# Scores and exponentials of a key tile in halves, over three PSUM banks in turn

## The chip, the cores and the metric

The kernel runs on one core of a Trainium2 chip. The time is device microseconds of one execution; the median of three runs of the kernel before is 517.49 us (517.35 to 517.85). A core has TensorE (matmuls, which first load weights and then stream columns), VectorE, ScalarE, GpSimd and SyncE (which issues transfers). Each engine works through its own queue in order and waits on semaphores. Matmul results go to PSUM, eight banks of 512 float32 columns on 128 partitions.

## The reference

A gated cross-attention block (16 batches, 56 queries each, 1500 context keys, 16 heads of 8) followed by a small mixture of experts:

```
q = layernorm(x) @ qw.T + qb;  k = ctx @ kw.T + kb;  v = ctx @ vw.T + vb
scores = (q * DH**-0.5) . k   per head;  masked entries -1e9
attn = softmax(scores) @ v @ ow.T + ob
x = x + tanh(g_xattn) * attn
x = x + tanh(g_ffn) * ffn(layernorm(x))     # 8 experts, top 2, and a shared one
```

Softmax is computed with the exact maximum of each query's row. The experts' part is not touched by the change.

## The kernel before

One unit of work is a batch k. While batch k's probabilities are made, the same pass also does part of the next batches: it computes maxima of batch k+1, values of k+1 and keys of k+2. A unit is a loop over j = 0..11, the twelve tiles of 128 keys (the last has 92). The orders are written out by hand for each engine (pe_unit, act_unit, dve_unit).

TensorE, in tile j: key matmuls for j = 0, 1, 2 (`pe_k`, L317); score matmuls of the next batch at slots given by the table `S_ORDER` (`pe_score`, L384), 24 a batch, two banks of `ring` in turn, each read by one maximum on VectorE (L607); then the transposed scores of this batch (`pe_scores_t`, L405): eight matmuls of 112 columns, one for each pair of heads, into `st`; value matmuls for j = 4, 5, 6 (`pe_v`, L355); and at every odd j the probability-value matmuls of the tiles j-3 and j-2 (`pe_pv`, L424; eight float32 matmuls a tile, which the profile counts as 16). At the unit's end the row of maxima is turned (L392) and copied by ScalarE into the queries of the next batch (L520).

ScalarE, in tile j: a key copy for j = 0, 1, 2 (L499), then the exponential of tile j (`act_exp`, L531), then a value copy for j = 4, 5, 6 (L511, L513).

`st` is two tiles by two banks: tile j writes banks 2(j % 2) and 2(j % 2) + 1, four pairs of heads (448 columns) in each. `st_made` is raised once a tile, after the eighth matmul; ScalarE then reads both banks in one instruction of 896 columns into `probs[j % 4]` and raises `exps_done`. Tile j of TensorE waits for `exps_done` of tile j-2, the last reader of its two banks. An exponential of tile j also waits for `pv_done` of tile j-4, the last reader of its `probs` buffer. VectorE reads the finished `pv` bank in tile 1 (`dve_norm`, L625 to L629), between two maxima. Batch 14 makes no keys, batch 15 neither keys, values nor scores of a next batch, but has matmuls of the second half of the kernel in its slots (L755, L763).

Of the kernel before, what the change touches and what calls it, by code (L numbers as in the profile page):

```python
# [7 lines left out]
ACT = mybir.ActivationFunctionType  # L8
# [6 lines left out]
B, S, D, H = 16, 56, 128, 16  # L15
# [3 lines left out]
KT = 12  # L19
KLAST = NK - (KT - 1) * P  # L20
PAIRS = H // 2
QW = 2 * S
HQ = H * S
# [4 lines left out]
QSPLIT = ONEROW - MROW  # L28
NR = S + 1
ROWS = MROW + NR  # L30
NCH = 3
CH = 512
NB = 3
# [47 lines left out]
def flamingo_kernel(nc, d, out):  # L81

    with ExitStack() as ctx:
# [84 lines left out]

        ring = ctx.enter_context(nc.psum_tensor("ring", [P, 3, 512], F32))
        st = ctx.enter_context(nc.psum_tensor("st", [P, 2, 2, 512], F32))  # L170
        pv = ctx.enter_context(nc.psum_tensor("pv", [P, 512], F32))
        pv_own = pv[:, 0:HG * S].rearrange("p (i q) -> p i q", i=HG)
        pv_last = pv[:, HG * S:(HG + 1) * S]
# [59 lines left out]
        def known(k, below):  # L233

            return isinstance(k, int) and k < below
# [34 lines left out]
        def sp_place_mask(sp, b):  # L270

            k, u, t = b
            w = buf(b, 2)
            sp.wait_ge(s["mask_ready"], k + 3)
            sp.wait_ge(s["mask_abs_done"], k + 3)
            if has(k, 3):
                sp_load_mask(sp, k + 3)
            if not known(k, 1):
                sp.wait_ge(s["st_made"], KT * k)
            for h in range(2):  # L280
                sp.dma_start(keys[MROW:P, w, :, h * HK:(h + 1) * HK],
                             mask_add[MROW * h:MROW * (h + 1), :].unsqueeze(1)
                             .to_broadcast([MROW, PAIRS, HK])).then_inc(mask_placed[w], 16)
# [109 lines left out]
                                      neg_max[:, p:p + 1], ident_h[:, :], start=True, stop=True)  # L393
            mm.then_inc(s["max_turned"], 1)

        def pe_scores_t(pe, b, j):

            k, u, t = b
            m = tile_keys(j)
            if j == 0:  # L400
                pe.wait_ge(s["max_copied"], k + 1)
            if j >= 2 or not known(k, 1):
                pe.wait_ge(s["exps_done"], KT * k + j - 1)
            for p in range(PAIRS):
                mm = nc.tensor.matmul(st[0:m, j % 2, p // 4, QW * (p % 4):QW * (p % 4 + 1)],  # L405
                                      keys[0:ROWS, u, p, j * P:j * P + m],
                                      qrs[0:ROWS, u, p, :, :].rearrange("r h q -> r (h q)"),
                                      start=True, stop=True)
            mm.then_inc(s["st_made"], 1)

        def pe_pv(pe, b, j):

            k, u, t = b
            m = tile_keys(j)
            pe.wait_ge(s["exps_done"], KT * k + j + 1)
            if j == 0:
                pe.wait_ge(s["v_stored"], NCH * (k + 1))
                if not known(k, 1):
                    pe.wait_ge(s["pv_read"], 2 * k)
            first = [(g, 0) for g in range(CG)] + [(g, 1) for g in range(CG)]  # L420
            for g, last in first if j == 0 else PV_ORDER:
                rows = slice(CW * g, CW * (g + 1))
                h, n = (WIDE + g, 1) if last else (HG * g, HG)
                mm = nc.tensor.matmul(pv[rows, last * HG * S:last * HG * S + n * S],  # L424
                                      v_ext[0:m, u, j, VW * h:VW * h + CW],
                                      probs[0:m, j % 4, S * h:S * (h + n)],
                                      start=(j == 0 and not last), stop=(j == KT - 1), skip_group_check=True)
            mm.then_inc(s["pv_done"], 1)
# [35 lines left out]
        def pe_unit(pe, b):  # L464
            k, u, t = b
            for j in range(KT):
                if j in K_STEPS:
                    if has(k, 2) and not (known(k, 0) and j == 0):
                        pe_k(pe, b, K_STEPS.index(j))
                    pe_slot(pe, b, j, 0)  # L470
                if has(k, 0):
                    pe_scores_t(pe, b, j)
                pe_slot(pe, b, j, 1)
                if k >= B - 2:
                    pe_ready_tiles(pe, k, j)
                if j == ANY_STEP and has(k, 2):
                    pe_any(pe, b)
                if j == ATTN_STEP and has(k, -1):
                    pe_attn(pe, b)
                if j in V_STEPS:  # L480
                    if has(k, 1):
                        pe_v(pe, b, V_STEPS.index(j), 0)
                    pe_slot(pe, b, j, 2)
                    if has(k, 1):
                        pe_v(pe, b, V_STEPS.index(j), 1)
                pe_slot(pe, b, j, 3)
                pe_pv_pair(pe, b, j)
                pe_slot(pe, b, j, 4)
                if j == TURN_STEP and has(k, 1):
                    pe_max_row(pe, b)  # L490
# [30 lines left out]
                                 .rearrange("r (x p) h q -> r x (p h q)", x=2),  # L521
                                 ring[ONEROW:ONEROW + 1, 0:2, 0:4 * QW], ACT.Copy).then_inc(s["max_copied"], 1)

        def act_exp(act, b, j):

            k, u, t = b
            m = tile_keys(j)
            act.wait_ge(s["st_made"], KT * k + j + 1)
            if j >= 4 or not known(k, 1):
                act.wait_ge(s["pv_done"], KT * k + j - 3)  # L530
            nc.scalar.activation(probs[0:m, j % 4, :].rearrange("p (h c) -> p h c", h=2),  # L531
                                 st[0:m, j % 2, :, 0:HQ // 2], ACT.Exp).then_inc(s["exps_done"], 1)

        def act_copy_mask(act, i, p0, p1, copied):

# [6 lines left out]
        def act_unit(act, b):  # L542
            k, u, t = b
            for j in range(KT):
                if j in K_STEPS and has(k, 2):
                    act_k(act, b, K_STEPS.index(j))
                if has(k, 0):
                    act_exp(act, b, j)
                if j in V_STEPS and has(k, 1):
                    act_v(act, b, V_STEPS.index(j))  # L550
                if known(k, 0) and j in COPY_STEPS:
                    act.wait_ge(s["mask_ready"], 2)
                    act_copy_mask(act, 1, *COPY_STEPS[j], s["second_copied"])
                if j == TURN_STEP and has(k, 1):
                    act_max_row(act, b)
# [136 lines left out]
        def pool_queries(pool, b):  # L692

            k, u, t = b
            pool.wait_ge(s["any_done"], k + 3)
            if not known(k, 1):
                pool.wait_ge(s["st_made"], KT * k)
            nc.gpsimd.tensor_tensor(qrs[0:ROWS, buf(b, 2), :, :, :],
                                    queries[:, :, k + 2:k + 3, :].to_broadcast([ROWS, PAIRS, 2, S]),
                                    any_key[0:ROWS, :, :].unsqueeze(1).to_broadcast([ROWS, PAIRS, 2, S]),  # L700
                                    ALU.mult).then_inc(s["qrs_made"], 1)
# [147 lines left out]
        def pool_split(pool, e):  # L849

            up, down = up_w[:, e % 2, :], down_w[:, e % 2, :, :].rearrange("p c h -> p (c h)")
            if e == 0:
                pool.wait_ge(s["st_made"], KT * (B - 2))
            pool.wait_ge(up_loaded[e % 2], 16 * (e // 2 + 1))
            nc.gpsimd.tensor_scalar(up, up, W_SCALE, None, ALU.mult).then_inc(s["up_scaled"], 1)
            pool.wait_ge(down_loaded[e % 2], 16 * (e // 2 + 1))
            nc.gpsimd.tensor_scalar(down, down, W_SCALE, None, ALU.mult).then_inc(s["down_scaled"], 1)
            pool.wait_ge(s["up_scaled"], e + 1)
            nc.gpsimd.tensor_tensor(split_w[e][:, 0, 0, :], up, zero[:, :].to_broadcast([P, HID]),
                                    ALU.add).then_inc(s["up_hi_split"], 1)  # L860
            pool.wait_ge(s["down_scaled"], e + 1)
            nc.gpsimd.tensor_tensor(split_w[e][:, 1, 0, :], down, zero[:, :].to_broadcast([P, HID]),
                                    ALU.add).then_inc(s["down_hi_split"], 1)
            pool.wait_ge(s["up_hi_split"], e + 1)
            nc.gpsimd.tensor_tensor(split_w[e][:, 0, 1, :], up, split_w[e][:, 0, 0, :],
                                    ALU.subtract).then_inc(s["up_split"], 1)
            pool.wait_ge(s["down_hi_split"], e + 1)
            nc.gpsimd.tensor_tensor(split_w[e][:, 1, 1, :], down, split_w[e][:, 1, 0, :],
                                    ALU.subtract).then_inc(s["down_split"], 1)

        def dve_split(dve, e):

            up, down = up_w[:, e % 2, :], down_w[:, e % 2, :, :].rearrange("p c h -> p (c h)")
            if e == HELD:
                dve.wait_ge(s["st_made"], KT * (B - 1))
            dve.wait_ge(up_loaded[e % 2], 16 * (e // 2 + 1))
            nc.vector.tensor_scalar(split_w[e][:, 0, 0, :], up, W_SCALE, None, ALU.mult).then_inc(s["up_hi_split"], 1)
            dve.wait_ge(down_loaded[e % 2], 16 * (e // 2 + 1))
# [567 lines left out]
```

## Time and profile before

| | us |
|---|---|
| median of three runs | 517.49 |
| span of the profiled execution | 514.7 |
| TensorE busy | 474.9 |
| VectorE busy | 405.2 |
| ScalarE busy | 344.8 |
| GpSimd busy | 160.6 |
| mean granted TensorE clock | 0.977 |

The span runs from the first to the last instruction of one profiled execution; the page gives no other time of that execution. Batches 1 to 13 repeat every 23.0 us; batch 0 begins at about 46 us and batch 15 ends at about 411 us, after which the experts' part runs. A busy time of TensorE counts matmuls that are in flight at once, so that 92% is not the share of its peak.

### The profile page before, as it was taken

To read this page: it belongs to the slowest core of one execution; us is meant where nothing else is said; L and a number is where in the kernel's file an instruction comes from. 1 tells how busy PE (TensorE), PEld (TensorE's weight loads), DVE (VectorE), ACT (ScalarE), POOL (GpSimd) and SP (SyncE) were. 2 spreads that over 40 slices of the span, in tenths; PEclk is the share of its full clock that TensorE was granted. 3 is DMA by queue.
4 is the path that set the end of the run, shared out by engine and by line. 5 is a ranking of instruction groups with operands and counts; after the bars stand their busy time and mean duration, and the time that the engine had idled before them with its cause. 6 is when DMAs were issued, how large, how long until landed. Compare 5 with 4: busy or idle time off the path is not lost.

```text
span 514.7 us, 15741 instructions
## 1 busy us (share of the span) xinstructions
PE 474.9 (92%) x6779; PEld 352.4 (68%) x6779; DVE 405.2 (79%) x785; ACT 344.8 (67%) x429; POOL 160.6 (31%) x142
## 2 busy tenths in 40 slices
PE   2487999999999999999999999999999989999993
PEld 1133777687867777686777778686778857777772
DVE  5987777878878877878877877888686768888776
ACT  3764676767676576757666666767655878778872
POOL 4160524426061523426061533516295000000000
PEclk9778999999999999999999999999999999999998
DMA  7588869997797969697797979777400201131001
GB/s 207 159 217 202 172 162 204 253 223 157 180 198 164 209 163 206 173 215 157 177 198 172 207 165 208 171 148 153 91 3 3 84 2 30 54 83 42 3 2 36
DMA packets 40344, 72.74 MB, mean 141 GB/s; under 512 B 4306, under 2 KB 27475, under 8 KB 40276
## 3 DMA queue, kind: packets, MB, share of 16 engines
q1 hardware_dynamic: 39490, 70.81, 61.3%
q8 instruction: 53, 0.87, 0.8%
q10 hardware_dynamic: 786, 0.94, 0.8%
q14 instruction: 15, 0.12, 0.1%
HBM read 24.28 MB, written 0.46 MB: 48 GB/s over the span
## 4 chain that ended last, share of the span: by engine, by line
PE 79%; DVE 13%; ACT 4%; issue 3%; DMA 1%; DVEq 0%
PE ring L384 17%; PE pv L424 16%; PE st L405 11%; PE ring L355 9%; PE st L930 7%; PE ring L317 6%; PE ring L983 6%; DVE max_part L607 4%; ACT v_ext L511 2%; PE pv L983 2%; PE ring L392 1%; PE ring L338 1%; DVE sums L629 1%; DMA x_tok<-in_x 1%; DVE own_pv L625 1%
## 5 line engine op out<-in xcount | busy, mean ns | idle before, releaser
L607 DVE TENSOR_REDUCE max_part<-ring 112x1 f32<-112x512 f32 (+1 forms) x384 | 245.1, 676 | 72.3 <-PE ring L384 72.2
L531 ACT ACTIVATE probs<-st 128x896 f32<-128x896 f32 x192 | 172.5, 916 | 74.2 <-PE st L405 72.1
L384 PE MATMUL ring<-keys,qrs 121*112 121x512 f16 (+1 forms) x384 | 150.9, 395 | 11.4 <-ACT keys L536 4.5
L405 PEld LDWEIGHTS st<-qrs,keys 121*128 121x128 f16 (+1 forms) x1536 | 97.6, 102 | 29.8 <-issue 9.2
L405 PE MATMUL st<-qrs,keys 121*128 121x112 f16 (+1 forms) x1536 | 107.1, 213 | 1.0 <-ACT qrs L520 1.0
L424 PE MATMUL pv<-probs,v_ext 128*32 128x168 f32 (+3 forms) x3072 | 94.0, 262 | 0.2
L424 PEld LDWEIGHTS pv<-probs,v_ext 128*32 128x32 f32 (+1 forms) x3072 | 73.4, 109 | 21.9 <-issue 11.6
L384 PEld LDWEIGHTS ring<-keys,qrs 121*112 121x112 f16 x384 | 50.1, 131 | 46.8 <-issue 22.0
L686 POOL TENSOR_TENSOR k_hi<-k_raw,zero 128x512 f16<-128x512 f32 (+1 forms) x45 | 45.8, 1018 | 85.2 <-ACT k_raw L499 85.0
L355 PE MATMUL ring<-w_qkv,ctxT 128*128 128x128 f32 (+1 forms) x384 | 60.0, 278 | 1.6 <-ACT v_ext L511 0.5
L355 PEld LDWEIGHTS ring<-w_qkv,ctxT 128*128 128x128 f32 (+1 forms) x384 | 56.3, 188 | 6.4 <-ACT v_ext L511 4.4
L958 DVE TENSOR_TENSOR keys<-probs,keys 128x896 f16<-128x896 f32 (+2 forms) x44 | 40.4, 919 | 17.6 <-ACT keys L951 17.3
L317 PE MATMUL ring<-ctxT,w_qkv 128*128 128x512 f32 (+1 forms) x94 | 52.0, 638 | 1.1 <-issue 1.1
L689 POOL TENSOR_TENSOR k_lo<-k_raw,k_hi 128x512 f16<-128x512 f32 (+1 forms) x45 | 51.2, 1138 | 3.5
L707 POOL TENSOR_TENSOR attn<-sums,recip 128x112 f32<-128x112 f32 x15 | 6.3, 422 | 142.1 <-DVE recip L636 142.1
L499 ACT ACTIVATE k_raw<-ring,biases 128x512 f32<-128x512 f32 (+1 forms) x45 | 30.5, 677 | 29.3 <-PE ring L317 27.4
L941 ACT ACTIVATE probs<-st,up_bias 128x896 f32<-128x896 f32 (+2 forms) x44 | 38.2, 869 | 16.6 <-PE st L930 16.3
L930 PE MATMUL st<-keys 128*128 128x512 f16 (+1 forms) x216 | 47.7, 353 | 0.7 <-ACT probs L941 0.7
L983 PE MATMUL ring<-keys 128*128 128x128 f16 x612 | 41.5, 219 | 1.5 <-DVE keys L958 1.5
L983 PEld LDWEIGHTS ring<-keys 128*128 128x128 f16 x612 | 36.5, 98 | 9.2 <-DVE keys L958 2.9
L511 ACT ACTIVATE v_ext<-ring 128x512 f32<-128x512 f32 (+1 forms) x48 | 27.1, 566 | 21.2 <-PE ring L355 21.2
L951 ACT ACTIVATE keys<-probs 128x896 f16<-128x896 f32 (+2 forms) x44 | 35.8, 814 | 1.4
(130 smaller groups left out, 367.6 us busy)
## 6 DMA issues: line engine op xcount, KB each, us to landing
keys<-mask_add SPq DMA_DIRECT2D x28, 750.0 KB, 8.8
ctxT<-in_ctx SPq DMA_DIRECT2D x16, 750.0 KB, 6.1
keys<-k_hi SPq DMA_DIRECT2D x30, 375.0 KB, 6.4
keys<-k_lo SPq DMA_DIRECT2D x30, 375.0 KB, 7.4
mask_raw<-in_mask SPq DMA_DIRECT2D x14, 375.0 KB, 3.7
up_w<-in_up_w SPq DMA_DIRECT2D x9, 256.0 KB, 2.9
down_w<-in_down_w SPq DMA_DIRECT2D x9, 256.0 KB, 3.3
keys<-keys SPq DMA_DIRECT2D x8, 128.0 KB, 2.5
```

What stands on the lines that cost most here:

```text
L317: nc.tensor.matmul((first_k[c] if known(k, -1) else misc)[:, 0:width(c)], w_qkv[:, 1, :], ctxT[:, w, chunk(c)], start=True, stop=True).the ...
L355: mm = nc.tensor.matmul(misc[0:m, i * P:(i + 1) * P], ctxT[:, buf(b, 1), j * P:j * P + m], w_qkv[:, 2, :], start=True, stop=True)
L384: nc.tensor.matmul(ring[0:QW, m % 2, 0:width(c)], qrs[0:ROWS, w, p, :, :].rearrange("r h q -> r (h q)"), keys[0:ROWS, w, p, chunk(c)], sta ...
L405: mm = nc.tensor.matmul(st[0:m, j % 2, p // 4, QW * (p % 4):QW * (p % 4 + 1)], keys[0:ROWS, u, p, j * P:j * P + m], qrs[0:ROWS, u, p, :, : ...
L424: mm = nc.tensor.matmul(pv[rows, last * HG * S:last * HG * S + n * S], v_ext[0:m, u, j, VW * h:VW * h + CW], probs[0:m, j % 4, S * h:S * ( ...
L531: nc.scalar.activation(probs[0:m, j % 4, :].rearrange("p (h c) -> p h c", h=2), st[0:m, j % 2, :, 0:HQ // 2], ACT.Exp).then_inc(s["exps_do ...
L607: nc.vector.tensor_reduce(max_part[:, p, c:c + 1], ring[0:QW, m % 2, 0:width(c)], AX.X, ALU.max).then_inc(s["max_read"], 1)
L686: nc.gpsimd.tensor_tensor(k_hi[:, chunk(c)], k_raw[:, chunk(c)], zero[:, :].to_broadcast([P, width(c)]), ALU.add).then_inc(s["k_hi_made"], 1)
L689: nc.gpsimd.tensor_tensor(k_lo[:, chunk(c)], k_raw[:, chunk(c)], k_hi[:, chunk(c)], ALU.subtract).then_inc(s["k_lo_made"], 1)
L930: mm = nc.tensor.matmul(st[:, n % 2, h, 0:cols], split_w[e][:, 0, w, c * P:(c + 1) * P], xn_p[:, x, 4 * P * h:4 * P * h + cols], start=(i ...
L958: nc.vector.tensor_tensor(hid[:, n % HR, 1, cols], hid_raw[n % 3][:, cols], hid[:, n % HR, 0, cols], ALU.subtract).then_inc(s["hid_lo_done ...
L983: mm = nc.tensor.matmul(down_banks[e % 2][t // 4][:, P * (t % 4):P * (t % 4 + 1)], hid[:, n % HR, x, P * t:P * (t + 1)], split_w[e][:, 1, ...
```

## The change

The four banks of `st` are addressed as a flat list `st_bank`, and three of them are used in turn during attention. `pe_scores_t` is called twice for each tile, for head pairs 0 to 3 and 4 to 7 (h = 0, 1). Half-tile n = 24 k + 2 j + h writes bank (2 j + h) % 3 and waits until half-exponential n - 3 is done; it raises `st_made` after its fourth matmul. `act_exp` is called twice as well, with 448 columns from one bank. All waits on `st_made` and `exps_done` elsewhere count 24 a batch in place of 12. The matmuls, their operands and their order stay the same; the expert part still uses all four banks.

```diff
+ST = 3
+SK = 2 * KT
+        st_bank = st[:, :, :, :].rearrange("p a h n -> p (a h) n")
-        def pe_scores_t(pe, b, j):
+        def pe_scores_t(pe, b, j, h):
             m = tile_keys(j)
-            if j == 0:
+            n = SK * k + 2 * j + h
+            bank = (2 * j + h) % ST
+            if (j, h) == (0, 0):
                 pe.wait_ge(s["max_copied"], k + 1)
-            if j >= 2 or not known(k, 1):
-                pe.wait_ge(s["exps_done"], KT * k + j - 1)
-            for p in range(PAIRS):
-                mm = nc.tensor.matmul(st[0:m, j % 2, p // 4, QW * (p % 4):QW * (p % 4 + 1)],
+            if n >= ST:
+                pe.wait_ge(s["exps_done"], n - ST + 1)
+            for p in range(4 * h, 4 * h + 4):
+                mm = nc.tensor.matmul(st_bank[0:m, bank, QW * (p % 4):QW * (p % 4 + 1)],
...
             mm.then_inc(s["st_made"], 1)
...
-            pe.wait_ge(s["exps_done"], KT * k + j + 1)
+            pe.wait_ge(s["exps_done"], SK * k + 2 * j + 2)
...
-                    pe_scores_t(pe, b, j)
+                    pe_scores_t(pe, b, j, 0)
+                    pe_scores_t(pe, b, j, 1)
...
-        def act_exp(act, b, j):
+        def act_exp(act, b, j, h):
-            act.wait_ge(s["st_made"], KT * k + j + 1)
-            if j >= 4 or not known(k, 1):
+            n = 2 * j + h
+            act.wait_ge(s["st_made"], SK * k + n + 1)
+            if h == 0 and (j >= 4 or not known(k, 1)):
                 act.wait_ge(s["pv_done"], KT * k + j - 3)
-            nc.scalar.activation(probs[0:m, j % 4, :].rearrange("p (h c) -> p h c", h=2),
-                                 st[0:m, j % 2, :, 0:HQ // 2], ACT.Exp).then_inc(s["exps_done"], 1)
+            nc.scalar.activation(probs[0:m, j % 4, HQ // 2 * h:HQ // 2 * (h + 1)],
+                                 st_bank[0:m, n % ST, 0:HQ // 2], ACT.Exp).then_inc(s["exps_done"], 1)
...
-                    act_exp(act, b, j)
+                    act_exp(act, b, j, 0)
+                    act_exp(act, b, j, 1)
```

TensorE's queue in tiles 2 and 3 of a batch (score matmuls of the next batch, L384 before and L387 after, around the transposed scores, L405 and L410), before:

```order
L384 MATMUL ring<-keys,qrs 112x512 [waits s_max_read]
L405 MATMUL st<-qrs,keys 128x112 [waits s_exps_done]
L405 MATMUL st<-qrs,keys 128x112 x7
L384 MATMUL ring<-keys,qrs 112x512 [waits s_max_read]
L405 MATMUL st<-qrs,keys 128x112 [waits s_exps_done]
L405 MATMUL st<-qrs,keys 128x112 x7
L384 MATMUL ring<-keys,qrs 112x512 [waits s_max_read]
```

And now the same stretch of TensorE's queue:

```order
L387 MATMUL ring<-keys,qrs 112x512 [waits s_max_read]
L410 MATMUL st<-qrs,keys 128x112 [waits s_exps_done]
L410 MATMUL st<-qrs,keys 128x112 x3
L410 MATMUL st<-qrs,keys 128x112 [waits s_exps_done]
L410 MATMUL st<-qrs,keys 128x112 x3
L387 MATMUL ring<-keys,qrs 112x512 [waits s_max_read]
L410 MATMUL st<-qrs,keys 128x112 [waits s_exps_done]
L410 MATMUL st<-qrs,keys 128x112 x3
L410 MATMUL st<-qrs,keys 128x112 [waits s_exps_done]
L410 MATMUL st<-qrs,keys 128x112 x3
L387 MATMUL ring<-keys,qrs 112x512 [waits s_max_read]
```

No matmul has moved; a second wait for exponentials stands in the middle of each tile.

TensorE's queue in tiles 10 and 11, at the end of a batch, with the first probability-value matmul (L424) behind, before:

```order
L405 MATMUL st<-qrs,keys 128x112 [waits s_exps_done]
L405 MATMUL st<-qrs,keys 128x112 x7
L384 MATMUL ring<-keys,qrs 112x476 [waits s_max_read]
L405 MATMUL st<-qrs,keys 92x112 [waits s_exps_done]
L405 MATMUL st<-qrs,keys 92x112 x7
L424 MATMUL pv<-probs,v_ext 32x168 [waits s_exps_done]
```

And now, with L429 for the probability-value matmul:

```order
L410 MATMUL st<-qrs,keys 128x112 [waits s_exps_done]
L410 MATMUL st<-qrs,keys 128x112 x3
L410 MATMUL st<-qrs,keys 128x112 [waits s_exps_done]
L410 MATMUL st<-qrs,keys 128x112 x3
L387 MATMUL ring<-keys,qrs 112x476 [waits s_max_read]
L410 MATMUL st<-qrs,keys 92x112 [waits s_exps_done]
L410 MATMUL st<-qrs,keys 92x112 x3
L410 MATMUL st<-qrs,keys 92x112 [waits s_exps_done]
L410 MATMUL st<-qrs,keys 92x112 x3
L429 MATMUL pv<-probs,v_ext 32x168 [waits s_exps_done]
```

One score matmul stands between the two tiles, as before; the second half of tile 11 now has a wait ahead of it.

ScalarE's queue at tiles 2 and 3, from the key copy (L499 before, L505 after) on, before:

```order
L499 ACTIVATE k_raw<-ring,biases 128x476 [waits s_k_lo_made,s_k_made]
L531 ACTIVATE probs<-st 128x896 [waits s_pv_done,s_st_made] x3
L511 ACTIVATE v_ext<-ring 128x4x16x8 [waits s_pv_done,s_v_made]
```

And now:

```order
L505 ACTIVATE k_raw<-ring,biases 128x476 [waits s_k_lo_made,s_k_made]
L538 ACTIVATE probs<-st 128x448 [waits s_pv_done,s_st_made]
L538 ACTIVATE probs<-st 128x448 [waits s_st_made]
L538 ACTIVATE probs<-st 128x448 [waits s_pv_done,s_st_made]
L538 ACTIVATE probs<-st 128x448 [waits s_st_made]
L538 ACTIVATE probs<-st 128x448 [waits s_pv_done,s_st_made]
```

Each exponential has become two of half the width; copies keep their place between tiles.

## Rows read from the trace of the kernel before

**Rows 1.** One batch: us, then busy us (instructions) per engine, clock, DMA share, GB/s.
```profile
210.20:233.20 23.00, 22.79 (x362) 17.25 (x357) 18.61 (x34) 15.40 (x21) 8.69 (x8) 1.00 0.84 185
```

**Rows 2.** The chain that ended last in the same batch: start us, us, what.
```profile
217.17 0.61 DVE max_part L607
217.78 0.04 issue
217.82 0.42 PE ring L384
...
221.29 0.61 ACT v_ext L511
```

**Rows 3.** ScalarE's instructions by shape, whole run: busy us, mean ns | idle before.
```profile
L531 ACT ACTIVATE probs<-st 128x896 f32<-128x896 f32 x176 | 159.6, 917 | 72.8 <-PE st L405 70.6
...
L511 ACT ACTIVATE v_ext<-ring 128x512 f32<-128x512 f32 x32 | 19.3, 602 | 15.0 <-PE ring L355 14.9
...
L511 ACT ACTIVATE v_ext<-ring 128x384 f32<-128x384 f32 x16 | 7.9, 493 | 6.3 <-PE ring L355 6.3
```

**Rows 4.** TensorE in tiles 2 and 3: start us, us, engine, line, what.
```profile
216.56 0.55 PE L405 MATMUL st<-qrs,keys 121*128 121x112 f16 x8
216.95 0.38 PE L384 MATMUL ring<-keys,qrs 121*112 121x512 f16 x1
217.17 0.56 PE L405 MATMUL st<-qrs,keys 121*128 121x112 f16 x8
217.82 0.42 PE L384 MATMUL ring<-keys,qrs 121*112 121x512 f16 x1
218.09 0.19 PE L326 MATMUL ring<-any_row,ones_h 128*128 128x56 f16 x1
```

**Rows 5.** ScalarE in tiles 2 and 3.
```profile
216.54 0.66 ACT L499 ACTIVATE k_raw<-ring,biases 128x476 f32<-128x476 f32 x1 [1.36 <-PE ring L317]
217.15 1.73 ACT L531 ACTIVATE probs<-st 128x896 f32<-128x896 f32 x2
```

**Rows 6.** TensorE in tiles 10 and 11 of the same batch.
```profile
231.20 0.56 PE L405 MATMUL st<-qrs,keys 121*128 121x112 f16 x8
231.59 0.37 PE L384 MATMUL ring<-keys,qrs 121*112 121x476 f16 x1
231.79 0.56 PE L405 MATMUL st<-qrs,keys 121*92 121x112 f16 x8
```

**Rows 7.** ScalarE in tiles 10 and 11 and behind them.
```profile
231.79 1.72 ACT L531 ACTIVATE probs<-st 128x896 f32<-128x896 f32 x2 [0.92 <-PE st L405]
233.69 0.91 ACT L520 ACTIVATE qrs<-ring 1x896 f16<-1x896 f32 x1 [0.18 <-PE ring L392]
```

**Rows 8.** TensorE, transposed scores of tiles 8 and 9.
```profile
228.17 0.56 PE L405 MATMUL st<-qrs,keys 121*128 121x112 f16 x8
...
229.36 0.56 PE L405 MATMUL st<-qrs,keys 121*128 121x112 f16 x8
```

**Rows 9.** TensorE, tiles 2 and 3 of batch 0 and of batch 14.
```profile
55.44 0.55 PE L405 MATMUL st<-qrs,keys 121*128 121x112 f16 x8
...
56.05 0.56 PE L405 MATMUL st<-qrs,keys 121*128 121x112 f16 x8
...
376.32 0.56 PE L405 MATMUL st<-qrs,keys 121*128 121x112 f16 x8
...
377.31 0.56 PE L405 MATMUL st<-qrs,keys 121*128 121x112 f16 x8
```

**Rows 10.** Batch 15: two pairs of tiles on TensorE, the last exponentials on ScalarE.
```profile
399.74 0.96 PE L405 MATMUL st<-qrs,keys 121*128 121x112 f16 x16
...
401.54 1.15 PE L405 MATMUL st<-qrs,keys 121*128 121x112 f16 x16
...
408.79 1.72 ACT L531 ACTIVATE probs<-st 128x896 f32<-128x896 f32 x2 [0.72 <-PE st L405]
```

**Rows 11.** Waits of the whole run: who waited for whom, us, times, longest.
```profile
PEld pv L424 <- ACT probs L531: 3.1, 14, 0.3
```

More of the change, by code:

```diff
@@ L278, in sp_place_mask @@
             if not known(k, 1):
-                sp.wait_ge(s["st_made"], KT * k)
+                sp.wait_ge(s["st_made"], SK * k)
             for h in range(2):
@@ L696, in pool_queries @@
             if not known(k, 1):
-                pool.wait_ge(s["st_made"], KT * k)
+                pool.wait_ge(s["st_made"], SK * k)
             nc.gpsimd.tensor_tensor(qrs[0:ROWS, buf(b, 2), :, :, :],
@@ L852, in pool_split @@
             if e == 0:
-                pool.wait_ge(s["st_made"], KT * (B - 2))
+                pool.wait_ge(s["st_made"], SK * (B - 2))
             pool.wait_ge(up_loaded[e % 2], 16 * (e // 2 + 1))
@@ L874, in dve_split @@
             if e == HELD:
-                dve.wait_ge(s["st_made"], KT * (B - 1))
+                dve.wait_ge(s["st_made"], SK * (B - 1))
             dve.wait_ge(up_loaded[e % 2], 16 * (e // 2 + 1))
```

## The prediction

> **What bounds the kernel now.** I read the page's busy table first (TensorE 92% of the span, nothing else above 79%), then the stretches of 23 us, then the chain of waits inside one of them, and last the timelines of TensorE and ScalarE side by side. A batch takes 23.00 us and TensorE is busy for 22.79 of it, at full granted clock (1.00, which is 2.4 GHz); VectorE has 18.61, ScalarE 15.40 [rows 1]. Busy time of pipelined matmuls overstates, so the chain counts: inside one batch it stays on TensorE except at two places. At 217.17 VectorE's maximum holds the next score matmul back until 217.78, and at 221.29 ScalarE's copy of values holds the next value matmul [rows 2]. Everything else is TensorE's own queue, back to back. So any new wait of TensorE between these two places is paid whole, and a faster or slower ScalarE counts only where TensorE waits for it.
>
> **What the change does to ScalarE.** Twelve exponentials of 896 columns become 24 of 448 in each of 16 batches: 192 become 384. One of 896 takes 917 ns. No row has 448, so I go by PSUM reads of other widths: 602 ns for 512 columns and 493 for 384, 0.85 ns a column [rows 3]. From 917 down, 917 - 448 x 0.85 = 536; from 512 down, 602 - 64 x 0.85 = 547. The bounds are the rows themselves, 493 and 602. I take 541. A tile then costs 2 x 541 = 1082 in place of 917, +0.165 us, and per batch 12 x 0.165 = 1.98 us of ScalarE: 15.40 becomes 17.4 of 23. That is off the path as long as it is early enough, and TensorE decides that. Back to back, two exponentials of 896 take 1.73 (0.865 + 0.865), so 0.05 of each overlaps the next [rows 5]; two halves then need 0.49 + 0.54 = 1.03.
>
> **What it does to the order of waits.** Before, four banks hold two whole tiles; tile j's eight matmuls wait only for the exponential of tile j-2. Now half-tile n waits for half-exponential n-3. For the first half of tile j that is the second half of j-2, the old condition. For the second half of tile j it is the first half of tile j-1, which is new. It is late where two tiles stand close together. Take tile j-1's first matmul at s. Eight matmuls of 112 columns stream in 0.39 (216.56 to 216.95), four in 0.20, the last one lasting 0.21: the first half is made at s + 0.36. ScalarE starts about 0.04 after that if free, takes 0.54, and TensorE answers 0.04 after an end (217.78 to 217.82) [rows 2, 4]. The release is at s + 0.98. The second half of tile j is due at the start of tile j plus 0.20. Tiles must therefore stand 0.78 apart, or TensorE stalls.
>
> **Place A, tiles 2 and 3.** They start at 216.56 and 217.17, 0.61 apart; the second half of tile 3 is due at 217.37 [rows 4]. ScalarE is not free at 216.96: the key copy runs until 217.20 and the exponential starts at 217.15 [rows 5], so the first half ends at 217.69 and TensorE is released at 217.73, 0.36 late. A matmul that was waited for also exposes its weight load: the one at 217.82 was followed after 0.27, one not waited for (216.95) after 0.22 [rows 4], so +0.05. Tile 3 ends at 217.73 + 0.05 + 0.20 = 217.98. But before, the next score matmul was itself held until 217.82, +0.05 exposed, 217.87: VectorE's wait covers 0.30 of 0.41. Loss 0.11 a batch. This cover is only there where VectorE's normalisation precedes it.
>
> **Place B, tiles 10 and 11.** They start at 231.20 and 231.79, 0.59 apart [rows 6], and ScalarE is free. Release at 231.20 + 0.98 = 232.18, due 231.99: 0.19 late, +0.05 exposed load, 0.24. Behind it in TensorE's queue stand the probability-value matmuls, the maxima turned into a row and the next batch's first key matmul, all on the chain, so nothing covers it. ScalarE's last halves end at 231.20 + 0.40 + 3 x 0.49 + 0.54 = 233.61; the copy of the row of maxima started at 233.69 [rows 7] and moves with TensorE to 233.93, so that is no second loss.
>
> **The other tiles.** Tiles 8 and 9 are the next closest, 228.17 and 229.36 [rows 8]: 1.19 apart, 0.41 to spare. The rest are 1.6 us or more apart. The earlier starts of exponentials gain nothing, since TensorE never ran out of them in this stretch. Key and value copies keep their place behind them on ScalarE and come no later: with ScalarE free, the two halves end at s + 0.40 + 0.49 + 0.54 = s + 1.43, and the single exponential, which had to await the eighth matmul's end at s + 0.56, ended at s + 0.60 + 0.92 = s + 1.52. Only behind a close pair is ScalarE later, by some 0.28 (2 and 3: 217.15 + 3 x 0.49 + 0.54 = 219.16 against 217.15 + 1.73 = 218.88), and what it does next begins about 1 us after that.
>
> **Sum.** Batches 1 to 13: 13 x (0.11 + 0.24) = 4.55 us. Batch 0 has tiles 2 and 3 at 55.44 and 56.05 [rows 9], the same 0.61, but no normalisation and so no cover: 0.41 + 0.24 = 0.65. Batch 14 makes no keys; its tiles 2 and 3 stand 0.99 apart (376.32, 377.31) [rows 9] and tiles 10 and 11 have the projection between them: 0. Batch 15 has no score matmuls between, so four pairs of tiles run directly one after the other, 16 matmuls at a time [rows 10]. Tile to tile is then 0.45, and a pair stalls 0.33 at least, plus 0.05: pair (2,3) 0.35 and the later ones up to as much. Walking it: the pair at 401.54 takes 1.15 where the one at 399.74 takes 0.96, it waited for an exponential already, so it adds only 0.1; (6,7) adds 0.3, (10,11) 0.3, and the last value matmuls, which waited for the exponential ending at 408.79 + 1.72 = 410.51 [rows 10], give back 0.15: 0.9 in all. Total 4.55 + 0.65 + 0.9 = 6.1 us. The span goes from 514.7 to 520.8. The page gives only the span; the median of the three runs is 517.5, 2.8 above it, for start and end outside the span. Forecast 517.5 + 6.1 = 523.6 us.
>
> **Unknown edges.** 12 more waits and 12 more increments a batch, 192 in all, on TensorE. A score matmul carries one of each and takes 0.22 for 512 columns, 0.213 at 2.4 GHz: 0.007 an edge. A whole tile takes 0.39 for 896 columns (0.373): 0.017 [rows 4]. Ends are 0 and 192 x 0.017 = 3.3 us; I take 0, since matmuls with satisfied waits follow at the column rate, and keep 3.3 for the range. With a half exponential of 493 or 602 instead of 541, the two places change by 0.05 or 0.06 each: 14 x 2 x 0.05 = 1.4 down, 1.7 up; the exposed load at 0 or 0.10 moves it by another 1.4.
>
> The Trainium skill, "TensorE: Matmul & The Clock Gate", section "The cost: per-tile semaphore tail", says that increments on matmul completions serialise, at 26.3 ns for each. An estimate by that page: 192 x 0.0263 = 5.0 us more, 528.6. The trace disagrees for a stream like this one: the score matmul with its own increment is followed at 0.22 us [rows 4], which leaves 0.007 for it.
>
> **Rivals.**
> 1. Every half edge costs, not only the late ones: TensorE can't load weights ahead across a wait. Priced by the exposed load of 0.05 at the other 192 - 28 = 164 edges: 8.2 us, 531.8. For it: loads do run ahead here. Against it: the tile at 217.17 also begins with a wait and starts 0.22 after its predecessor [rows 4]. Chance 0.07.
> 2. No change: the late halves are absorbed. That needs a first-half exponential of about 0.35 us, or slack behind place B. Nothing under 0.49 for such a width [rows 3], and the chain shows no slack. Time 517.5 to 518.5. Chance 0.06.
> 3. Faster: the value matmuls wait for exponentials 14 times, 3.1 us in total [rows 11], and halves that start 0.2 earlier remove it while the bank wait is always met: 517.5 - 3.1 = 514.4. It decides where an exponential's end precedes a value matmul by less than 0.1. Against it: the value matmuls between tiles 3 and 4 (from 218.2 us on) need tiles 0 and 1, whose exponentials stand ahead of the key copy of 216.54 on ScalarE [rows 5] and so had ended 1.7 us before; the 0.2 are a gap between weight loads, and the name on it is a guess of the profile. Chance 0.04.
> The forecast keeps 0.83, with its own range 521.5 to 526.
>
> **How the numbers follow.** 0.2% is 1.0 us, about what a measurement of this kernel tells from nothing. Faster 0.04, same 0.06, slower 0.90. The range: down to 520 (short exponentials, covered loads, half the last batch), up to 527.5 (edges at 0.017 and long exponentials).
>
> **What would show it.** An exponential of 448 near 541 ns, ScalarE near 17.4 us a batch, a batch of 23.35 us; TensorE waiting for an exponential twice a batch, before the second half of tiles 3 and 11 and nowhere else, 0.3 to 0.4 and 0.2 us; the wait for VectorE behind tile 3 gone; batch 15 about 0.9 longer. Wrong if a batch keeps 23.00, if the waits stand elsewhere, or if all tiles grow by the same amount.

## The result and the profile after

The changed kernel takes 521.89 us (median of 4 runs, 520.58 to 522.54) against 517.42 (4 runs): ratio 1.0089, 95% interval 1.0072 to 1.0106. It is slower by 4.5 us; the forecast was 6.1.

The profiled execution has a span of 520.0 us against 514.7. One batch of the middle, for comparison with [rows 1] (columns as there):

```profile
235.71:258.97 23.26, 22.95 (x361) 17.28 (x356) 18.62 (x34) 15.80 (x32) 8.69 (x8) 1.00 0.83 184
```

A batch is 0.26 longer than the 23.00 of [rows 1]; the granted clock is the same, 1.00; ScalarE is busy only 0.40 longer. The span splits where TensorE turns the maxima into a row, once a batch (the first matmuls of L392 before, L395 after):

| stretch, us | before | after | difference |
|---|---|---|---|
| up to batch 0 | 45.71 | 47.11 | +1.40 |
| batch 0 | 25.92 | 25.22 | -0.70 |
| batches 1 to 13 | 299.51 | 302.96 | +3.45 |
| batch 14 | 24.28 | 24.27 | 0 |
| batch 15 | 15.67 | 16.83 | +1.16 |
| experts | 103.61 | 103.61 | 0 |

The first line is not the change: the work up to batch 0 is the same, and that stretch lasts between 45.37 and 47.11 us in the eight traces of kernels with two score banks. Batch 0 as a whole can't be compared either. It begins at a low granted clock: in the kernel before 0.50, the lower level of 1.2 GHz, from 48 to 52 us, behind two us in which TensorE was busy for 0.92, and 1.00 again from 54, with TensorE busy without a break since 48. Its mean clock was 0.87 before and 0.93 after; kernels below have 24.67 us at 0.93 and 26.26 at 0.87. From tile 2 of batch 0 on, however, both kernels have the full clock (1.00), and there the change can be read. Before, from tile 2 at 55.44 [rows 9]:

```profile
56.66 0.19 PE L326 MATMUL ring<-any_row,ones_h 128*128 128x56 f16 x1
71.63 0.56 PE L392 MATMUL ring<-ident_h,neg_max 112*1 112x112 f16 x8
```

After, from tile 2 at 55.55, with the late half of tile 3:

```profile
55.55 0.56 PE L410 MATMUL st<-qrs,keys 121*128 121x112 f16 x8
56.68 0.37 PE L410 MATMUL st<-qrs,keys 121*128 121x112 f16 x4 [0.16 <-ACT probs L538]
57.11 0.19 PE L329 MATMUL ring<-any_row,ones_h 128*128 128x56 f16 x1
72.32 0.56 PE L395 MATMUL ring<-ident_h,neg_max 112*1 112x112 f16 x8
```

From tile 2 to the turned row it is 16.19 before and 16.77 after, 0.58 more, of which 0.34 lie ahead of the small matmul (1.22 and 1.56), that is at tiles 2 and 3. The change costs 0.58 in batch 0, 3.45 in batches 1 to 13, nothing in batch 14 and 1.16 in batch 15: 5.2 us by the trace. The medians differ by 4.5, with an interval of 3.7 to 5.5.

The chain in place A (tiles 2 and 3) now runs through ScalarE, where [rows 2] ran through VectorE's maximum (start us, us, what):

```profile
217.91 0.82 PE ring L320 x2
218.72 0.02 issue
218.74 0.02 ACT k_raw L505
218.77 0.53 issue
219.30 0.54 ACT probs L538
219.84 0.05 issue
219.89 0.37 PE st L410 x4
220.26 0.22 PE ring L387
```

TensorE waits for the first half-exponential of tile 2, which follows the key copy. The same place on TensorE's timeline, to be read beside [rows 4]:

```profile
219.16 0.38 PE L387 MATMUL ring<-keys,qrs 121*112 121x512 f16 x1
219.37 0.36 PE L410 MATMUL st<-qrs,keys 121*128 121x112 f16 x4
219.89 0.37 PE L410 MATMUL st<-qrs,keys 121*128 121x112 f16 x4 [0.16 <-ACT probs L538]
220.10 0.38 PE L387 MATMUL ring<-keys,qrs 121*112 121x512 f16 x1
220.31 0.19 PE L329 MATMUL ring<-any_row,ones_h 128*128 128x56 f16 x1
```

The halves of tile 3 start 0.52 apart, where 0.20 is the pace without a wait: TensorE waits 0.32. Yet from the score matmul between tiles 2 and 3 to the small matmul of L329 it is 1.15 us, and was 218.09 - 216.95 = 1.14 [rows 4]: one wait has taken the place of the other. Place B (tiles 10 and 11), in the chain:

```profile
233.59 0.40 PE st L410 x8
233.99 0.20 PE ring L387
234.19 0.20 PE st L410 x4
234.39 0.04 issue
234.43 0.40 PE st L410 x4
234.82 0.89 PE pv L429 x24
```

The two tiles take 233.59 to 234.82, 1.23, where three groups without a stop take 0.40 + 0.20 + 0.39 = 0.99: 0.24 more. Next, a pair of tiles of batch 15 in the chain (beside [rows 10]), and behind it ScalarE's half-exponentials, over the whole run (beside [rows 3]) and in place A, four in a row (beside [rows 5]):

```profile
403.93 0.33 PE st L410 x4
404.25 0.02 issue
404.28 0.55 ACT probs L538
404.83 0.05 issue
404.88 0.37 PE st L410 x4
405.25 0.89 PE pv L429 x28
```

```profile
L538 ACT ACTIVATE probs<-st 128x448 f32<-128x448 f32 x352 | 170.0, 543 | 59.2 <-PE st L410 59.1
219.30 1.84 ACT L538 ACTIVATE probs<-st 128x448 f32<-128x448 f32 x4
```

### The profile page after: what moved, and what is told of

It reads as the page before. It is cut to its first block, busy times and chain, and to the rows that moved or that the text cites. A ratio compares the mean times of both kernels' runs of the same rounds, so it can differ in the third digit from the quotient of the medians.

```text
span 520.0 us, 15933 instructions
## 1 busy us (share of the span) xinstructions
PE 479.1 (92%) x6779; PEld 353.4 (68%) x6779; DVE 405.7 (78%) x785; ACT 351.9 (68%) x621; POOL 160.5 (31%) x142
## 3 DMA queue, kind: packets, MB, share of 16 engines
HBM read 24.28 MB, written 0.46 MB: 48 GB/s over the span
## 4 chain that ended last, share of the span: by engine, by line
PE 81%; DVE 9%; ACT 5%; issue 3%; DMA 1%; DVEq 0%
PE pv L429 17%; PE ring L387 16%; PE st L410 12%; PE ring L358 9%; PE ring L320 8%; PE st L938 7%; PE ring L991 6%; DVE max_part L615 2%; ACT v_ext L517 2%; ACT probs L538 2%; PE pv L991 2%; PE ring L395 1%; PE ring L341 1%; DMA x_tok<-in_x 1%; DVE attn L1006 1%
## 5 line engine op out<-in xcount | busy, mean ns | idle before, releaser
L538 ACT ACTIVATE probs<-st 128x448 f32<-128x448 f32 (+1 forms) x384 | 183.8, 544 | 60.6 <-PE st L410 60.6
L387 PE MATMUL ring<-keys,qrs 121*112 121x512 f16 (+1 forms) x384 | 151.3, 396 | 10.1 <-ACT keys L543 4.5
L410 PEld LDWEIGHTS st<-qrs,keys 121*128 121x128 f16 (+1 forms) x1536 | 98.4, 102 | 37.8 <-ACT probs L538 12.3
L410 PE MATMUL st<-qrs,keys 121*128 121x112 f16 (+1 forms) x1536 | 112.5, 213 | 4.7 <-ACT probs L538 3.2
L429 PE MATMUL pv<-probs,v_ext 128*32 128x168 f32 (+3 forms) x3072 | 93.8, 262 | 0.2 <-issue 0.2
L429 PEld LDWEIGHTS pv<-probs,v_ext 128*32 128x32 f32 (+1 forms) x3072 | 73.3, 109 | 22.0 <-issue 11.2
L387 PEld LDWEIGHTS ring<-keys,qrs 121*112 121x112 f16 x384 | 50.3, 132 | 43.2 <-issue 21.7
L505 ACT ACTIVATE k_raw<-ring,biases 128x512 f32<-128x512 f32 (+1 forms) x45 | 30.5, 677 | 30.2 <-PE ring L320 28.3
```

What stands on the lines that cost most here:

```text
L387: nc.tensor.matmul(ring[0:QW, m % 2, 0:width(c)], qrs[0:ROWS, w, p, :, :].rearrange("r h q -> r (h q)"), keys[0:ROWS, w, p, chunk(c)], sta ...
L410: mm = nc.tensor.matmul(st_bank[0:m, bank, QW * (p % 4):QW * (p % 4 + 1)], keys[0:ROWS, u, p, j * P:j * P + m], qrs[0:ROWS, u, p, :, :].re ...
L538: nc.scalar.activation(probs[0:m, j % 4, HQ // 2 * h:HQ // 2 * (h + 1)], st_bank[0:m, n % ST, 0:HQ // 2], ACT.Exp).then_inc(s["exps_done"], 1)
```

## Experiments

All ratios are to the kernel before, run beside each kernel on the same chip, with their 95% interval. Whole ratios carry the unrelated spread of the first 70 us and of one or two longer batches (the last point of the document), so the length of a steady batch in the trace, which otherwise repeats to 0.01 us within a kernel, is the finer measure; a table of it stands behind the first four. Code cuts are marked by dots, and an edit that an earlier experiment has shown is not shown again.

### Four banks in turn

```diff
-ST = 3
+ST = 4
```

> The changed kernel with four banks in turn in place of three (half n waits for half-exponential n-4). Theory A, the loss comes only from the late release of the second half of a tile under three banks: the extra 0.24 us before tile 11 and the wait in tile 3 go, the batch is 23.00 us again, and batch 15 is at most 0.3 us shorter than before, since its exponentials start earlier: 517.1 us, ratio 0.999 to 1.000. Theory B, every half costs (12 more waits, increments and exponentials a batch, 192 in all): it stays at the changed kernel's 521.9, ratio 1.009. The two are 4.8 us apart.

516.31 us, ratio 0.9991 (0.9978 to 1.0005). A batch is 23.00, and ScalarE is busy as in the changed kernel:

```profile
209.33:232.33 23.00, 22.78 (x365) 17.27 (x355) 18.60 (x34) 15.80 (x33) 8.69 (x8) 1.00 0.83 185
```

The halves cost nothing; what cost was that there were three banks for them. Theory B falls. (Edges here and below are the waits and increments of semaphores that the halves add.)

### Four banks, waits as for three

```diff
-            if n >= ST:
-                pe.wait_ge(s["exps_done"], n - ST + 1)
+            if n >= 3:
+                pe.wait_ge(s["exps_done"], n - 2)
```

> Four banks in turn, but each half still waits for half-exponential n-3, as with three banks. Theory A, the wait is the price and not the bank itself: the same as the changed kernel, 521.9 us, ratio 1.009, batch of 23.26 us. Rival, sharing fewer banks costs by itself (a bank written right behind its reader): near 517.4, ratio 1.000 to 1.002.

520.95 us, ratio 1.0090 (1.0058 to 1.0121), a batch of 23.26, batch 15 16.83: the changed kernel to the hundredth. It is the wait, not the sharing of a bank: with and without it on the same four banks, a batch is 23.26 and 23.00.

### TensorE in halves, whole exponentials

```diff
-            n = 2 * j + h
-            act.wait_ge(s["st_made"], SK * k + n + 1)
+            act.wait_ge(s["st_made"], SK * k + 2 * j + 2)
...
-            if n >= ST:
-                pe.wait_ge(s["exps_done"], n - ST + 1)
+            if j >= 2 or not known(k, 1):
+                pe.wait_ge(s["exps_done"], KT * k + j - 1)
...
```

> The exponentials are whole again (896 columns, four banks as two pairs, as before); only TensorE keeps the second wait and the second increment in each tile, both of which change no time of release. Theory A: an edge whose wait is met costs nothing: 517.4, ratio 0.999 to 1.001. Theory B, edges cost on TensorE: at 0.007 to 0.017 us each, 1.3 to 3.3 us, ratio 1.0026 to 1.0064; at 26.3 ns an increment (the Trainium skill, TensorE: Matmul & The Clock Gate, The cost: per-tile semaphore tail) 5.0 us, ratio 1.010.

516.07 us, ratio 0.9984 (0.9968 to 1.0001), a batch of 23.00. An edge with a met wait costs no measurable time: 12 of them change a batch by less than 0.01, so under 0.001 us each. The 26.3 ns an increment of the Trainium skill (TensorE: Matmul & The Clock Gate, section "The cost: per-tile semaphore tail") don't appear in this stream; they would have made a batch 0.32 longer. The section speaks of tiles packed into the array, whose matmuls run at the same time; no run here packs these matmuls so, and the measurement decides for this stream.

### The wait only before the second half of tile 11

```diff
+            late = 3 if (j, h) == (KT - 1, 1) else ST
-            if n >= ST:
-                pe.wait_ge(s["exps_done"], n - ST + 1)
+            if n >= late:
+                pe.wait_ge(s["exps_done"], n - late + 1)
```

> Four banks and halves, the wait of three banks kept only at the second half of tile 11 (once a batch). Theory A with the traces of both kernels: place B is the price of 0.24 us in batches 0 to 13, none in 14, 0.44 in batch 15 of which 0.3 is given back: 3.4 + 0.1 = 3.5 us above the kernel with four banks, 520.7, ratio 1.006 to 1.007; a batch of 23.24. If places A and B shared the loss evenly it would be 2.3 us, ratio 1.004.

518.26 us, ratio 1.0037 (1.0019 to 1.0054), below the 1.006 expected. By the trace the batch is 23.23 to 23.24, as expected, and batch 15 0.19 longer than with four banks (15.59, 15.40): 13 x 0.235 + 0.19 = 3.2 us, without batch 0. The spans of the two profiled executions (516.1, 514.5) differ by 1.6 only: batch 0 was 0.9 shorter here (24.86, 25.75), and batches 1 to 13 together only 2.0 longer (302.07, 300.07), since the run with four banks had two longer batches (23.22 and 23.87) and this one none. That is what is missing in this pair of traces; that it is the same in the ratio is likely and not shown.

| kernel | a batch, us | batch 15, us |
|---|---|---|
| before | 23.00 | 15.67 |
| changed | 23.26 | 16.83 |
| four banks | 23.00 | 15.40 |
| four banks, waits as for three | 23.26 | 16.83 |
| TensorE in halves only | 23.00 | 15.67 |
| wait at tile 11 only | 23.235 | 15.59 |

So place B is 0.235 a batch and place A the remaining 0.03.

### Tile 11's second half behind the probability-value matmuls

```diff
                     pe_scores_t(pe, b, j, 0)
-                    pe_scores_t(pe, b, j, 1)
+                    if j < KT - 1:
+                        pe_scores_t(pe, b, j, 1)
...
                 pe_pv_pair(pe, b, j)
+                if j == KT - 1 and has(k, 0):
+                    pe_scores_t(pe, b, j, 1)
```

> The changed kernel (three banks) with the second half of tile 11 issued behind the probability-value matmuls of its step. Theory A: its release is then long past, the 0.235 us of place B goes in batches 0 to 13, one more change between the two kinds of matmul costs up to 0.05, ScalarE's last half exponential ends 0.05 to 0.1 later than the copy of the maxima wants, which is about its slack: a batch of 23.03 to 23.10, ratio 1.002 to 1.004. Rival, place B only moves (the copy of the row of maxima becomes late on ScalarE and holds the next batch): a batch of 23.2 or more, ratio 1.007 to 1.009.

522.93 us, ratio 1.0110 (1.0083 to 1.0138), a batch of 23.32: 0.06 longer than in the changed kernel. Batch and ratio are both outside what was expected. A miss. The chain where the moved half now stands, behind the value matmuls at the end of one batch, and below it place B of the next batch, now with one half of tile 11:

```profile
211.30 0.34 PE st L410 x4
211.64 0.48 PE ring L395 x8
212.12 1.05 PE ring L320 x2
213.18 0.12 issue
...
233.33 0.20 PE ring L387
233.53 0.20 PE st L410 x4
233.73 0.89 PE pv L429 x24
```

The wait is gone, but the four float16 matmuls right behind the float32 ones take 0.34 in place of 0.20, the turned row, now behind float16 matmuls and not behind float32 ones, 0.48 in place of 0.41, and the next score matmul starts 0.12 behind the key matmuls and not 0.04, since ScalarE's copy is late: 0.14 + 0.07 + 0.08 = 0.29 of new costs against 0.235 saved. I had allowed 0.05 for the first of them. This sum is read from the chain; no run takes the three apart.

### A third score bank from the bank left free

```diff
+        def score_bank(m):
+            return ring[:, m % 3, :] if m % 3 < 2 else st_bank[:, 3, :]
...
-            if m >= 2:
-                pe.wait_ge(s["max_read"], SCORES * (k + 1) + m - 1)
+            if m >= 3:
+                pe.wait_ge(s["max_read"], SCORES * (k + 1) + m - 2)
```

> As the run before it, and the bank that the change left unused becomes a third bank for the score matmuls of the next batch, each of which then waits for the maximum three back and not two. If ScalarE's release of tile 3's second half is what stands in place A now, as the changed kernel's chain shows, this gains nothing there: a batch within 0.03 us of the run before it. Rival, VectorE's wait was still part of the price: down by 0.1 or more.

518.82 us, ratio 1.0032 (1.0017 to 1.0048). A steady batch is 23.32 again, as theory A has it. The gain is elsewhere and was not foreseen. Batch 14, which has no keys between its score matmuls and waited for VectorE, falls from 24.58 to 23.28. And the stretch ahead of batch 0, in which TensorE's score matmuls wait for maxima as well (waits of over 0.15 us for VectorE's maxima, 2.7 us in all before and 1.1 here), falls from 45.72 to 44.13; it is 43.84 to 44.38 in all five traces with three score banks, and never under 45.37 with two.

### Tile 3's second half behind its score matmul

```diff
-                    if j < KT - 1:
+                    if j < KT - 1 and j != 3:
                         pe_scores_t(pe, b, j, 1)
                 pe_slot(pe, b, j, 1)
+                if j == 3 and has(k, 0):
+                    pe_scores_t(pe, b, j, 1)
```

> As the run before it, and tile 3's second half stands behind the score matmul that followed it, so that this matmul fills the wait for the exponential. With three score banks it needs no maximum of its own neighbourhood. Both waits of place A, VectorE's of before and ScalarE's of the change, are then filled: 0.2 us less than the run before it, a batch of 22.85 to 22.95, ratio 0.997 to 1.001. Rival, VectorE is now the limit between tiles 3 and 4 (its maxima follow without a gap there) and takes the gain back: no change.

516.15 us, ratio 0.9979 (0.9965 to 0.9994), a batch of 23.10. The step is 0.22, as expected (0.2); the batch is above the range I gave, which was worked out before it was known that the two runs ahead of it have 23.32 and not 23.07.

### Four banks in batch 15

```diff
-            bank = (2 * j + h) % ST
+            banks_now = ST + (k == B - 1)
+            back = banks_now if 2 * j + h >= ST else ST
+            bank = (2 * j + h) % banks_now
```

> As the run before it, with four banks in turn in batch 15 alone, which has no scores of a next batch and so needs no third score bank. Theory A: the four pairs of tiles of batch 15 lose the 0.42 us each that they had under three banks, of which 0.33 had been given back behind them: 1.2 us less than the run before it, ratio 0.995 to 0.998, the fastest of all.

514.94 us, ratio 0.9954 (0.9935 to 0.9973). Batch 15 goes from 17.05 to 15.80, 1.25 less and 1.2 expected.

### The changed kernel with one score matmul between the halves of tile 10

```diff
-                   ... (9, 1), (9, 4), (10, 1))
+                   ... (9, 1), (10, 5), (10, 1))
...
                     pe_scores_t(pe, b, j, 0)
-                    pe_scores_t(pe, b, j, 1)
+                if j == 10:
+                    pe_slot(pe, b, j, 5)
+                if has(k, 0):
+                    pe_scores_t(pe, b, j, 1)
```

> The changed kernel (three banks, two score banks) with one edit of order: the score matmul that stood ahead of tile 10 now stands between its two halves. No kind of matmul changes place against the other kind. Tile 11's second half is then due 0.20 later after the start of tile 10, at 0.99 with a release at 0.98 to 1.01. Theory A: the 0.235 us of place B goes almost whole, a batch of 23.03 to 23.06, ratio 1.001 to 1.005 (batch 15 keeps its 1.2 us). If place B were not a matter of distance but of the queue behind it: 23.2 or more, ratio 1.007 to 1.009.

520.43 us, ratio 1.0057 (1.0038 to 1.0076), a batch of 23.03, the first of the range. The ratio is above its range of 1.001 to 1.005; in the profiled execution batches 5 and 10 lasted 23.98 and 24.25 us, 1.7 more than the same two of the kernel before, and batch 0 0.3 more. With nothing but 0.20 us more between two tiles, place B is gone and place A's 0.03 is what stays; the chain:

```profile
232.57 0.32 PE st L410 x4
232.89 0.20 PE ring L387
233.09 0.20 PE st L410 x4
233.29 0.22 PE ring L387
233.51 0.41 PE st L410 x8
233.92 0.89 PE pv L429 x24
```

This settles the mechanism of place B: it is the distance of two tiles against the time to the first half's release.

### Tile 11 back in its place

```diff
-                if j == KT - 1 and has(k, 0):
-                    pe_scores_t(pe, b, j, 1)
```

> Third score bank, tile 3's second half behind its score matmul, four banks in batch 15, and tile 11's second half back in its place (not behind the probability-value matmuls). The trace of the run with it moved there showed 0.30 us of new costs (0.14 and 0.07 where float16 matmuls follow the float32 ones once more, 0.08 of ScalarE's late copy) against 0.24 saved. Expected: a batch of 23.04 in place of 23.10, ratio 0.9935 to 0.996.

513.22 us, ratio 0.9932 (0.9909 to 0.9955), a batch of 23.04, as expected; batch 15 goes from 15.80 to 15.40.

### Both, and the score matmul between the halves of tile 10

```diff
-                    if j != 3:
+                    if j not in (3, 10):
                         pe_scores_t(pe, b, j, 1)
+                if j == 10:
+                    pe_slot(pe, b, j, 5)
+                    if has(k, 0):
+                        pe_scores_t(pe, b, j, 1)
```

> As the run before it, and the score matmul ahead of tile 10 between its halves. Place B's 0.24 goes too: a batch of 22.80, 13 batches by 0.46 and batches 14 and 15 less than before: ratio 0.985 to 0.990, the fastest of all. Rival, the maximum of the moved score matmul comes 0.2 later and VectorE's chain to the end of the batch (the merge, the turned row) becomes the limit: a batch of 22.95 or more.

510.14 us, ratio 0.9861 (0.9839 to 0.9883): 1.4% faster than the kernel before, the fastest of all. Of the 6.1 us between the two profiled spans (508.6, 514.7), 1.9 stand ahead of batch 0, 0.9 in batch 0, 1.6 in batches 1 to 13, 1.5 in batch 14 and 0.3 in batch 15. A batch is 22.81:

```profile
229.23:252.04 22.81, 22.70 (x365) 17.21 (x356) 18.64 (x34) 15.80 (x33) 8.70 (x8) 1.00 0.86 188
```

And place A in its chain, where neither VectorE nor ScalarE stands any more; the 0.31 for four matmuls, in place of 0.20, is what remains of the late half, 0.11:

```profile
236.25 0.22 PE ring L391
236.47 0.20 PE st L416 x4
236.66 0.22 PE ring L391
236.88 0.31 PE st L416 x4
237.19 0.03 PE ring L329
```

## Why the prediction was right, and what it missed

**The mechanism was right.** The price is the second half of a tile waiting for the first half-exponential of the tile before. Shown by four banks with and without that wait (0.9991 and 1.0090), and for place B alone by keeping only its wait and by widening the distance of its two tiles.

**Place B, right.** Forecast 0.24, measured 0.24 in the chain and 0.235 between two kernels. Uncovered, as read from the chain. Of it 0.20 is wait (forecast 0.19), and 0.04 stands behind the first matmul that was waited for (forecast 0.05).

**Place A, a term mis-sized.** Forecast 0.11, measured 0.03; over 13 batches this is 1.0 us too high. The step that failed is the release on ScalarE and the load exposed behind it. I let the exponential start 0.61 behind the start of the key copy, as in [rows 5]; a half started 0.55 to 0.56 behind it (219.30 against 218.74). And I added 0.05 for an exposed weight load; the four matmuls of the late half took 219.89 to 220.10, 0.21, with nothing exposed. Both together are 0.09, about the 0.08 that the term was too high, and the wait was then nearly as long as VectorE's had been. That VectorE's wait is the cover is shown by batch 0, which has none: there the halves of tile 3 start the same 0.52 apart, and the place costs 0.34, some ten times as much.

The cover was read too short. The chain of the kernel before leaves TensorE not at 217.17 but at 215.74, and stays on VectorE, through the normalisation, until 217.78; [rows 2] shows its end only:

```profile
215.74 0.04 DVE max_part L607
215.78 0.57 issue
216.35 0.32 DVE own_pv L625
```

So "everything else is TensorE's own queue, back to back" does not hold for these 2.0 us. It changed no term, since the wait that ends last there was the one that was priced.

**ScalarE's time, wrong, without consequence on the path.** I forecast 17.4 us a batch and 1.03 for two halves; it is 15.80 and, in place A, 0.97 (219.30 to 220.27). A half does last 543 ns (forecast 541). The error was in the overlap: two exponentials in 1.73 with the last one lasting 0.92 stand 0.81 apart and overlap by 0.10 [rows 3, 5]; I halved the 1.73 and took 0.05. And the forecast of busy time had no overlap at all: it added 12 x 0.165 by mean durations. Time in which two instructions of an engine overlap counts once in its busy time; four halves in 1.84 against two whole ones in 1.73 are 0.055 a tile and not 0.165.

**Batch 15, right in kind, too low.** Forecast 0.9, measured 1.16. In the chain 16 matmuls take 0.33 + 0.02 + 0.55 + 0.05 + 0.37 = 1.32 up to the value matmuls. Before it was 0.91 for pairs (2, 3) and (6, 7), which lost 0.41 to 0.42 each, and 1.10 for (4, 5), which had a wait already and lost 0.22. I had spaced adjacent tiles by 0.45, about half of a pair's 0.91; the tiles are 0.39 to 0.40 apart, and the last 0.10 belongs to the step into the float32 matmuls. Pair (10, 11) lost 0.44, and the end gave back 0.33 and not 0.15: 0.42 + 0.22 + 0.42 + 0.44 - 0.33 = 1.17. The forecast had 0.35 + 0.1 + 0.3 + 0.3 - 0.15.

**Batch 14, right**: 24.28 and 24.27. **Batch 0, right**: forecast 0.41 + 0.24 = 0.65, measured 0.34 + 0.24 = 0.58 from tile 2 on, where the clock is the same.

**Edges, right**: taken as 0 and measured as 0 with whole exponentials. **The sum**: 0.58 + 13 x 0.265 + 1.16 = 5.2 of the 6.1 forecast; the medians show 4.5. The 0.9 between is 1.1 too much in batches 1 to 13 and 0.1 in batch 0, less 0.3 too little in batch 15. Of the 2.8 us that the forecast put outside the span, 1.8 are (521.82 and 520.0 for one execution); the other 1.0 is that the profiled execution was a shorter one. The difference forecast doesn't depend on it.

**The rivals.** Half edges cost: excluded by four banks and by TensorE in halves. No change through cover: true of place A almost wholly, not of place B. Faster because the value matmuls get their exponentials earlier: with four banks batch 15 is 0.27 shorter, where the last value matmuls do wait for exponentials in the chain, but a steady batch 0.00. The wait of [rows 11] still stands there (3.4 us, 16 times), so its 3.1 us were not to be gained.

## What to carry to other kernels

When buffers shrink, work out for each producer the distance between the two users of one buffer in the queue, and compare it with the time from first use to release; only the closest pairs pay, and here moving one independent instruction between them removed the price of place B. A freed buffer is worth something only where it is spent: here the same change, with its free bank given to the scores (and back to the exponentials in batch 15) and two edits of order, turns 0.9% slower into 1.4% faster. Before an instruction is moved out of a wait, count what its new neighbours cost.

## What the runs showed of the hardware that was not expected

- Back-to-back ScalarE instructions overlap by about 0.1 us whether they are 896 or 448 columns wide: two of 0.917 take 1.73, four of 0.543 take 1.84, which is 0.10 and 0.11 an overlap. Halving twelve instructions cost 0.40 us of busy time a batch and not 2.
- Four float16 matmuls of 112 columns behind a group of float32 ones took 0.34 and 0.32 us in the chain (the run with tile 11's half moved, the one with a score matmul between the halves of tile 10) and 0.20 elsewhere; the step into the float32 ones took 0.10 (16 matmuls in 0.91 against two groups of eight in 0.40). Whether it is the data type, the 32-column weights of the float32 matmuls or the load of the next weights was not separated.
- Twelve more waits and increments in TensorE's stream, all met in time, changed a batch of 23.00 us by less than 0.01.
- One or two batches of a trace (batches 5 and 10, most often) last up to 1.2 us longer in nearly all these kernels, the kernel before too (23.48); the run with the wait at tile 11 only has none. In the longest, 24.25 us, TensorE stands idle for 0.78 us between two value matmuls (from 301.86) and waits for nothing that the profile shows. The cause stays open.
